# A new table of order for all engines in a fused attention and linear layer on eight cores

**Profile.** One profiled execution on the slowest core, in us unless ns is written; L12 is line 12 of the kernel. 1 busy time (PEld: TensorE's weight loads), 2 busy tenths in 40 slices (PEclk: granted clock), 3 DMA queues, 4 the chain that ended last, 5 costly groups with the idle time before them and its releaser, 6 DMA issues.

```text
span 376.5 us, 6188 instructions; the slowest of 8 cores (371.4 to 376.5 us)
## 1 busy us (share of the span) xinstructions
PE 337.1 (90%) x2112; PEld 226.1 (60%) x2112; DVE 292.6 (78%) x806; ACT 170.6 (45%) x410; POOL 110.6 (29%) x138
## 2 busy tenths in 40 slices
PE   0886678999999996999996999989999999899992
PEld 0565355665556744756754555443787888688881
DVE  2685649996984899879998869895799879974364
ACT  3651112845957724856616859685172410141000
POOL 0032050330202246320363284846222008320000
PEclk9999558899999998799997899966999999999998
DMA  7957963570065063561263485410581532110022
GB/s 197 301 163 119 172 254 87 195 139 6 0 89 161 38 88 113 141 88 57 38 108 86 141 169 148 141 32 25 173 319 45 167 133 74 55 45 0 7 106 111
DMA packets 16563, 42.65 MB, mean 113 GB/s; under 512 B 3852, under 2 KB 4236, under 8 KB 16532
## 3 DMA queue, kind: packets, MB, share of 16 engines
q1 hardware_dynamic: 16532, 42.26, 42.9%
HBM read 29.03 MB, written 6.35 MB: 94 GB/s over the span
## 4 chain that ended last, share of the span: by engine, by line
PE 68%; DVE 15%; issue 8%; DMA 3%; ACT 3%; SPq 1%; POOL 1%; DVEq 0%; ACTq 0%
PE ps L704 15%; PE ps L780 10%; PE ps L682 9%; PE ps L747 9%; PE ps L651 8%; DVE wst L1041 7%; PE ps L716 7%; PE ps L719 6%; DMA probs<-x_other 3%; ACT probs L819 2%; PE ps L759 2%; DVE wst L1053 1%; PE ps L640 1%; DVE absmax L992 1%; PE ps L769 1%
## 5 line engine op out<-in xcount | busy, mean ns | idle before, releaser
L966 DVE CUSTOM_DVE_ANT_0 unused<-ps,distance 128x256 bf16<-128x256 f32 (+2 forms) x192 | 104.6, 598 | 27.6 <-PE ps L682 27.0
L819 ACT ACTIVATE probs<-ps 128x512 f32<-128x512 f32 (+7 forms) x256 | 91.7, 418 | 25.2 <-PE ps L704 20.4
L682 PE MATMUL ps<-ks,qs 96*128 96x256 f32 (+2 forms) x192 | 75.7, 423 | 10.6 <-DVE mxf L966 6.2
L704 PE MATMUL ps<-qs,ks 116*128 116x512 f32 (+4 forms) x176 | 79.8, 465 | 2.9 <-ACT probs L819 1.7
L704 PEld LDWEIGHTS ps<-qs,ks 116*128 116x128 f32 x176 | 37.0, 211 | 35.3 <-ACT probs L819 31.1
L651 PE MATMUL ps<-xw,wqs 128*128 128x512 f32 x192 | 51.6, 407 | 7.3 <-DVE qst L950 4.0
L1199 POOL TENSOR_SCALAR_AFFINE_SELECT probs<-probs 128x256 f32<-128x256 f32 x64 | 27.2, 429 | 102.1 <-ACT probs L819 101.6
L682 PEld LDWEIGHTS ps<-ks,qs 96*128 96x128 f32 x192 | 41.1, 219 | 21.1 <-DVE mxf L966 10.6
L651 PEld LDWEIGHTS ps<-xw,wqs 128*128 128x128 f32 x192 | 36.9, 198 | 15.6 <-issue 4.5
L716 PE MATMUL ps<-probs,v 128*32 128x64 f32 (+7 forms) x512 | 43.8, 415 | 0.0
L719 PE MATMUL ps<-probs,ones 128*32 128x64 f32 (+7 forms) x512 | 42.5, 409 | 0.0
(11 more groups left out here) (121 smaller groups left out, 444.6 us busy)
## 6 DMA issues: line engine op xcount, KB each, us to landing
wst<-wf SPq DMA_DIRECT2D x13, 512.0 KB, 6.4
qs<-qst SPq DMA_DIRECT2D x24, 256.0 KB, 5.6
w_raw<-wq SPq DMA_DIRECT2D x8, 512.0 KB, 9.0
wf_d<-wst SPq DMA_DIRECT2D x8, 512.0 KB, 3.4
w_raw<-wo SPq DMA_DIRECT2D x8, 512.0 KB, 6.6
w_raw<-wf_d SPq DMA_DIRECT2D x8, 512.0 KB, 4.1
probs<-x_own SPq DMA_DIRECT2D x4, 512.0 KB, 7.6
probs<-x_other SPq DMA_DIRECT2D x4, 512.0 KB, 13.8
```

Of the source, the lines that this page charges most:

```text
L682: nc.tensor.matmul(mx_ps[use_of(g, m) % MXB][:, 0:keys], qs[0:3 * D, g % 2, h, q * P:(q + 1) * P], ks[0:3 * D, k0:k0 + keys], start=True, ...
L704: nc.tensor.matmul(o, ks[0:KR, n * P:(n + 1) * P], qs[0:KR, t % 2, h:h + heads, STEP * n:TQ], start=True, stop=True).then_inc(sc_done, 1)
L819: nc.scalar.activation(prob(n)[:, h, :], sc_ps[(t * SC + i) % SCB][:, at_col:at_col + N], ACT.Exp, scale=SLOPE[t * HPG + h]).then_inc(exp_ ...
L966: nc.vector.tensor_tensor_reduce(out=unused[:, m % 2, 0:keys], in0=mx_ps[use % MXB][:, 0:keys], in1=distance[:, d0:d0 + keys], scale=1.0, ...
```

**Timings so far.**

| | before |
|---|---|
| median of 2 runs | 380.74 us (380.42 to 381.06) |
| the profiled execution's own time | 378.24 us |
| its span, slowest core | 376.5 us (cores: 371.4 to 376.5) |
| granted TensorE clock, mean of that core | 0.928 |
| TensorE matmul busy | 337.1 us (90%) |
| VectorE busy | 292.6 us (78%) |
| ScalarE busy | 170.6 us (45%) |
| GpSimd busy | 110.6 us (29%) |

**Reference program.**

```python
# hidden_states x: (4, 1024, 1024); NUM_HEADS = 32, HEAD_DIM d = 32
qkv = x @ Wqkv                                   # 32 query heads, one key and one value head
scores = einsum('bqhd,bkd->bhqk', q, k) * d ** -0.5
scores = where(causal, scores + slopes[h] * (pos_k - pos_q), -1e30)
attn = einsum('bhqk,bkd->bqhd', softmax(scores), v).reshape(B, S, H)
x = layernorm(x + attn @ Wo)

scale = max(abs(weight in groups of 128)) / 7    # a group: 128 numbers of a row
w_q = clip(round(weight / scale), -8, 7) * scale
x = layernorm(x + (einsum('bsd,od->bso', x, w_q) + bias))
```

**Patch.** The table `TIMES` gets new numbers for every entry on SyncE, TensorE, ScalarE, VectorE and GpSimd; nothing else is edited. Instructions, buffers and waits are the same, and the order of the items on each engine follows the new numbers. Only the order of the numbers on one engine counts, not their size. An item of group g that stands at distance d (in groups) behind the first one gets the time beginning + factor * d. The pieces of a group span 0.65 of such units, its eight projection steps 0.735, its scores 0.80, and the 24 exact steps of a tile 0.69.

```diff
--- before.py
+++ after.py
--- before.py
+++ after.py
     "PE": {
         "project": {
-            1: (-0.1985, 0.0288), 2: (4.7549, 2.1825), 3: (11.1821, 0.6435), 4: (15.3749, 2.1997), 5: (32.9138, 0.8407),
-            6: (36.3078, 2.8621), 7: (50.4447, 0.8456),
+            1: (-13.022764, 5.167471), 2: (6.232085, 2.368109), 3: (8.158569, 0.709526), 4: (27.71791, 0.609045),
+            5: (55.753216, 0.303968), 6: (63.572253, 1.265746), 7: (84.599433, 7.57853),
         "piece": {
-            0: (4.4027, 1.0359), 1: (10.8093, 0.8402), 2: (12.4082, 0.5847), 3: (32.902, 0.704), 4: (36.5879, 1.0056),
-            5: (50.219, 0.7335), 6: (59.5166, 0.6869), 7: (63.8768, 0.7356),
+            0: (1.562125, 0.020504), 1: (7.893371, 0.820874), 2: (16.30434, 0.696891), 3: (55.035513, 0.634775),
+            4: (63.456124, 1.037476), 5: (84.53985, 0.822386), 6: (95.746992, 0.539595), 7: (101.043142, 0.728631),
         "turn_maxima": {
-            0: (5.2362, 0.0361), 1: (11.876, 0.2328), 2: (31.3055, 0.1198), 3: (34.3094, 0.4469), 4: (42.3161, 0.238),
-            5: (50.9613, 0.0371), 6: (61.2926, 0.2649), 7: (71.4332, 3.8519),
+            0: (6.690069, 0.942626), 1: (15.076782, 1.801448), 2: (47.241742, 1.164092), 3: (60.192782, 1.110015),
+            4: (67.474644, 1.43364), 5: (90.54377, 2.824357), 6: (100.357087, 3.242165), 7: (108.127661, 0.476133),
         "score": {
-            0: (10.8819, 0.523), 1: (12.4296, 0.4372), 2: (32.9183, 0.5162), 3: (36.5554, 0.7479), 4: (50.2563, 0.5242),
-            5: (59.5683, 0.4413), 6: (63.9576, 0.4937), 7: (93.3596, 3.1136),
+            0: (8.062277, 0.458529), 1: (16.359735, 0.501824), 2: (55.074946, 0.472553), 3: (63.477024, 0.730272),
+            4: (84.562887, 0.577667), 5: (95.73267, 0.405807), 6: (101.095343, 0.52316), 7: (128.534668, 8),
...
         "attended": {
-            0: (105.12, 1.7557), 1: (109.167, 0.0223), 2: (109.283, 2.3867), 3: (114.457, 4.1242), 4: (117.617, 6.1166),
-            5: (118.469, 0.1697), 6: (120.628, 0.2184), 7: (126.937, 1.8247),
+            0: (151.825413, 5.33567), 1: (156.34507, 0.152162), 2: (175.866869, 0.037703), 3: (180.640375, 5.075634),
+            4: (182.774558, 0.040559), 5: (184.699237, 4.37303), 6: (186.711803, 0.1366), 7: (203.577823, 0.075171),
         "turn_weights": {
-            0: (108.822, 1.0094), 1: (113.012, 4.6239), 2: (118.074, 2.6517), 3: (119.656, 7.8402), 4: (123.985, 1.2635),
-            5: (134.402, 0.2854), 6: (136.552, 0.02), 7: (138.046, 1.9728),
-        },
-        "turn_rows": {0: (115.144, 0.0597), 1: (120.979, 0.2787), 2: (130.958, 0.0697), 3: (136.337, 0.0216)},
+            0: (155.575284, 3.867926), 1: (162.21148, 0.056668), 2: (184.513821, 1.732819), 3: (185.479434, 2.868402),
+            4: (195.571995, 0.161736), 5: (206.33538, 0.147023), 6: (207.903622, 0.812405), 7: (214.410387, 1.007434),
+        },
+        "turn_rows": {0: (182.275453, 0.760095), 1: (185.896868, 0.479117), 2: (207.199255, 0.086921), 3: (209.154651, 2.223672)},
         "linear": {
-            0: (125.322, 0.1053), 1: (134.5, 5.7913), 2: (137.696, 0.0659), 3: (139.546, 1.5695), 4: (142.793, 0.0438),
-            5: (146.332, 0.6657), 6: (176.75, 0.0707), 7: (184.11, 0.3333),
+            0: (197.167051, 0.458596), 1: (207.897463, 8), 2: (213.832169, 3.437353), 3: (216.308226, 0.122126),
+            4: (221.765293, 0.088912), 5: (235.457542, 0.823697), 6: (264.212565, 0.086285), 7: (289.740779, 8),
...
     "DVE": {
         "take_piece": {
-            0: (-9.5581, 0.0249), 1: (10.7656, 0.7637), 2: (50.8054, 0.0212), 3: (57.6858, 0.2258), 4: (78.5791, 0.3355),
-            5: (96.3962, 0.3979), 6: (111.897, 0.0476), 7: (118.932, 0.0658),
+            0: (-22.953806, 1.662638), 1: (11.251424, 1.23121), 2: (79.06911, 0.670231), 3: (85.939288, 0.029545),
+            4: (113.648243, 0.961686), 5: (133.655222, 0.097866), 6: (161.716594, 0.028154), 7: (172.621246, 0.385729),
         "split_maxima": {
-            0: (-7.4701, 0.2465), 1: (29.826, 0.1032), 2: (54.6455, 0.2801), 3: (63.6604, 0.0317), 4: (83.0166, 1.0476),
-            5: (98.5895, 0.2474), 6: (117.62, 1.8976), 7: (119.394, 0.3713),
+            0: (-3.820874, 0.633562), 1: (33.774052, 0.663549), 2: (80.102294, 6.720149), 3: (91.300502, 0.084591),
+            4: (123.557108, 0.024817), 5: (147.303192, 7.254818), 6: (167.568675, 1.924595), 7: (177.786451, 1.665435),
...
         "group_maxima": {
-            0: (0.0369, 3.3412), 1: (1.6602, 0.33), 2: (2.5094, 0.464), 3: (10.8778, 7.835), 4: (11.0916, 0.0298),
-            5: (11.3496, 0.1122), 6: (26.2756, 0.143), 7: (27.3471, 8),
+            0: (-17.418425, 0.592895), 1: (-1.278968, 0.140849), 2: (8.830328, 0.225116), 3: (11.533119, 0.919913),
+            4: (11.736775, 0.057312), 5: (24.543927, 0.398553), 6: (29.704633, 0.155169), 7: (32.070172, 0.02),
...
         "exact_step": {
-            0: (50.8819, 0.2827), 1: (63.2502, 3.0566), 2: (84.7777, 0.0623), 3: (100.855, 0.2106), 4: (129.105, 0.123),
-            5: (129.462, 0.6021), 6: (139.997, 1.2056), 7: (161.356, 0.1751),
+            0: (79.911867, 1.925761), 1: (86.241534, 1.062432), 2: (123.637463, 0.153951), 3: (147.102811, 0.486031),
+            4: (180.466437, 0.367053), 5: (184.58443, 0.372777), 6: (201.335542, 0.038256), 7: (224.485585, 0.424599),
...
```

More of the change, by code:

```diff
@@ L182 @@
         "put_queries": {
-            1: (-15.0594, 0.1576), 2: (22.8665, 0.0384), 3: (30.6016, 0.1862), 4: (52.0027, 0.0686), 5: (72.0576, 0.1359),
-            6: (85.8769, 0.046), 7: (102.821, 0.1313),
+            1: (-42.539876, 0.736524), 2: (32.53353, 0.105116), 3: (41.906916, 0.318825), 4: (71.143463, 4.634472),
+            5: (109.845622, 1.153519), 6: (131.006594, 0.082772), 7: (154.83903, 0.043835),
         },
         "put_maxima": {
-            0: (5.6237, 0.1403), 1: (23.4305, 0.1838), 2: (31.2158, 2.4178), 3: (52.1643, 1.1946), 4: (79.9793, 0.0235),
@@ L188 @@
-            5: (88.9102, 0.6499), 6: (103.563, 3.6754), 7: (120.203, 0.0273),
+            0: (-2.988231, 1.407435), 1: (34.439477, 0.182688), 2: (43.830812, 4.455886), 3: (80.307306, 0.477894),
+            4: (113.390298, 0.976772), 5: (133.03199, 0.021816), 6: (165.464876, 0.032954), 7: (185.076643, 0.174099),
         },
         "load_wq": {
-            2: (-21.6018, 0.0556), 3: (-10.1324, 0.3347), 4: (4.2944, 6.6197), 5: (12.2759, 0.0994), 6: (35.9003, 0.1246),
-            7: (50.0321, 5.1079),
+            2: (-52.717985, 0.188881), 3: (-37.438585, 1.209349), 4: (-4.686389, 0.188823), 5: (8.389131, 0.492272),
@@ L193 @@
+            6: (50.949349, 4.965895), 7: (56.023953, 1.877361),
         },
         "load_w": {
[3 rows of a table removed]
[4 rows of a table added]
         },
         "store_w": {
-            0: (56.4033, 5.4492), 1: (83.2923, 0.3205), 2: (113.727, 0.1543), 3: (118.091, 2.4446), 4: (133.737, 1.81),
-            5: (140.512, 0.5553), 6: (144.897, 0.0903), 7: (162.213, 0.3163),
+            0: (88.859899, 0.158627), 1: (123.970409, 0.798611), 2: (176.050433, 3.771656), 3: (193.013499, 0.041579),
+            4: (211.786171, 0.380664), 5: (238.280299, 0.674921), 6: (249.436955, 1.657868), 7: (251.57505, 5.28577),
@@ L209 @@
-            5: (116.104, 0.9687), 6: (126.208, 0.1342),
+            0: (35.847153, 8), 1: (56.534876, 0.998858), 2: (117.827026, 0.042342), 3: (126.13718, 1.116079),
+            4: (152.76965, 0.664387), 5: (177.054568, 0.128932), 6: (186.592546, 1.145219),
         },
         "put_reciprocals": {
-            0: (31.0846, 0.4216), 1: (54.355, 0.9541), 2: (80.9829, 0.0333), 3: (93.4337, 0.451), 4: (104.181, 0.5196),
-            5: (123.217, 1.461), 6: (126.764, 4.1047),
+            0: (45.83702, 0.26211), 1: (83.54255, 1.75095), 2: (125.755669, 0.546535), 3: (151.643311, 4.901695),
@@ L214 @@
+            4: (169.509996, 1.367687), 5: (180.547825, 1.2254), 6: (194.020793, 0.030492),
         },
         "get_reciprocals": {
-            0: (38.3716, 5.3321), 1: (60.7435, 0.0272), 2: (95.0077, 0.0214), 3: (104.804, 0.1478), 4: (114.132, 2.3588),
-            5: (125.121, 0.0569), 6: (130.214, 2.47),
-        },
-        "load_bias": {None: (154.298, 7.4638)},
-        "load_rows": {0: (132.024, 0.0452), 1: (136.876, 0.2849), 2: (143.107, 0.1061), 3: (146.889, 0.5787)},
+            0: (55.06601, 0.40329), 1: (91.475669, 0.244548), 2: (135.598576, 2.773913), 3: (170.878171, 0.716602),
@@ L221 @@
+            4: (184.894729, 0.068639), 5: (192.876582, 0.409527), 6: (206.290284, 1.803394),
+        },
+        "load_bias": {None: (236.949485, 1.215605)},
+        "load_rows": {0: (215.347512, 0.288594), 1: (221.764597, 0.02), 2: (230.122596, 0.327547), 3: (234.298827, 0.333025)},
         "load_back": {
-            0: (130.847, 3.1833), 1: (131, 0.0237), 2: (143.852, 0.0329), 3: (147.462, 1.3017), 4: (149.274, 1.6824),
-            5: (154.164, 2.5305), 6: (155.813, 0.2996), 7: (172.45, 4.2843),
```

(102 more changed lines are left out.)

19 lines of the change are left out of this document (4 added, 15 removed), and 14 rows, old and new, of the table TIMES.

**Estimate beforehand.** Behind the start VectorE was taken to bound the kernel (37.43 of 40 us busy from 120 to 160). 380.7 - 3.0 (start) - 2.7 (middle) = 375 us, 363 to 388 in 8 of 10 cases.

**After the run.** Change in run time: -3.2%.

The kernel with the new table takes 367.71 us (median; 366.18 to 370.34) against 380.07 us (378.36 to 381.75) in the same set of runs: a ratio of 0.9682, 95% interval 0.9649 to 0.9714, so some 12.1 us or 3.2% faster. The profiled execution's span falls from 376.5 to 364.5 us.

A forecast was written before the change was run, and what follows sets the result against it.

The forecast's parts named there:

- The start: Group 0 on TensorE: all pieces ahead of projection 2, maxima turned near 55.7 us against 58.73, 3.0 us earlier.
- The middle: Stretches behind the start, bounded by VectorE: may win or lose a few us; 2.7 us off as middle estimate.
- the winning change: Split of group 2 among tile 0's exact steps instead of behind them: on the winning side, no size of its own.
- The way to a slower result: Splits of groups 3 and 5 behind more exact steps: scores 5.2 and 3.8 us later, 389.7 us; over 2% slower 0.16.
- The finish: Attended, turned rows and weights, linear at the end: nearly the same order in both tables, priced at zero.

**Why the prediction had the direction right and the size wrong.**

**The main cause.** In the old order TensorE mixed the projection of a later group's queries into the pieces and scores that it exchanges with VectorE, and then had too little to do while VectorE quantized; in the new order that projection is one block behind the exchange. The traces are lined up here by the turn of the maxima, one short matmul of TensorE for each group. From the turn of group 2 to that of group 4 the kernel gained 5.2 us of the 12.1 us in all (55.6 us to 50.5, on every core alike). With two projections mixed in again and all else new, that stretch took 53.6 us and the kernel lost 4.0 us. Two smaller causes stand beside it. With the old start put back, the kernel lost 3.2 us. With VectorE's rounding of one tile put ahead of the exact steps (its quantizing steps) of the next, it lost 2.9 us; GpSimd's work then fell on those steps. The three losses make 10.1 us, but each is known only to 2 or 3 us, and that they simply add was not shown.

With the whole old order of TensorE put back and all else new, none of the gain was left (381.0 us, a ratio to before of 1.0052, where the new order has 0.9682). That does not show that TensorE's order carries all of it: from the turn of group 4 to that of group 6 that run still took 2.1 us less than the old kernel, but from the turn of group 2 to that of group 4 it took 1.9 us more, and behind the turn of group 6 it took 3.6 us more. Part of that is misfit of the old order to the new ones, as TensorE waited 6.1 us for queries from VectorE, against 4.0 in the old kernel.

**Why a block of projection pays.** Mixed with the pieces and scores, projection 5 made TensorE the slower engine there: VectorE took the 24 pieces of the group beside it in 15.7 us (116.7 to 132.4), against 12.6 us (112.5 to 125.1) when TensorE did pieces and scores alone. Mixed into the otherwise new order it was 15.7 us again. Then VectorE had 15 us of exact and rounding steps, and TensorE only 8 us of values (sums of another group) to do meanwhile. So each engine waited in turn. As one block of 5.6 us the projection instead runs while VectorE is already at its exact steps. In before TensorE was busy 6.29 us of the ten from 140 to 150 at a clock of 0.90, and in the next ten full but at 0.76; with the blocks put into the old order it was busy 9.31 us, at a clock of 1.00 in both.

**The start was priced right for the slowest core.** The prediction put the first turn of maxima at 55.7 us and the gain at 3.0 us, from moving all pieces of group 0 ahead of projection 2; the trace shows the turn at 55.39 us, 3.3 us earlier, and taking the old start into the new order cost 3.2 us. The price is that of the slowest core's trace. On three cores of before, GpSimd had the projection's weights ready by 45.6 us at the latest, against 49.1 on the slowest, and the first turn came at 54.2 to 54.5 us without the move; what the move does is to bring the late cores to where these stood (54.1 to 55.4 us on all eight in after).

**The middle was sized wrong: this is the step that failed.** For the stretches that VectorE bounds, the prediction took 2.7 us off as a middle estimate that no row was behind. The two traces show 0.9, 5.2 and 2.8 us there, 8.9 us in all. Two things were left unread. One was that the projections changed their place: the tables show it, and the old trace shows TensorE idle for 3.7 of the 10 us behind the values of that stretch; 3.2 of the 5.2 us went when they were mixed again. The other was GpSimd. The prediction held that a gain can come only from waits and from work at a low TensorE clock; but VectorE's own work became shorter too, 287.7 us busy instead of 292.6 with the same instructions. One row was taken as the price of eight exact steps, 2.18 us, while the same trace has eight of them in 6.77 us beside four GpSimd operations. In the stretch from 120 to 160 us, which VectorE was said to bound with 37.43 us busy, eight steps took 4.7 us beside GpSimd (five in 3.31, three in 1.37), and the same eight 2.33 us in the new order. How the rest of the 8.9 us divides between the two was not measured.

**The reason given for a gain there did not hold.** The split of group 2's maxima (a VectorE step that its scores wait for), moved among the exact steps of tile 0, was named as the winning change. It did come sooner, 0.3 us behind its turn instead of 2.2. But TensorE has 8 us of work there (the sums with the values of the group ahead), and the first scores came 8.7 us behind the turn instead of 9.0; the stretch up to that turn, from the turn of group 1, took 25.8 us in both traces.

**The way to a slower result did not come about.** It was said that the splits of groups 3 and 5, standing deeper in the exact steps, would hold their scores back by 5.2 and 3.8 us. In the trace of after the blocks have moved the turns that the splits wait for: the turn of group 3 stands at 129.75 us and its split follows at 131.72, and the split of group 5 follows 0.3 us behind its turn. Moving the two splits beside the blocks in the old order left the gain as it was (ratio 0.9935, against 0.9915 with the blocks alone).

**The finish was rightly priced at zero.** From the turn of group 6 to the last matmul it took 153.4 us before and 153.5 after.

**What fell on the way.** One idea was that a few moves from the new table would bring most of the gain into the old one. The two blocks alone gave 0.85% (376.7 us against 379.6); with the splits, and then with the start beside them, no more could be told. With three further moves that kept GpSimd off the exact steps these did get short, yet the kernel took 380.8 us (ratio 0.9983): ScalarE's old order has a copy of output weights ahead of the exponentials, the copy now waited 4.95 us for its load, and TensorE waited 5.62 us for the exponentials. VectorE's new order with all other engines old made the kernel 4.7% slower. So no engine's column of the table was shown to pay by itself. What stays open is the rest, some 2 us if the three losses add, what TensorE's new order would do with all others old, and what VectorE's old order would do with all others new; neither was tried.

**What to carry to other kernels.**

With queues worked in order on five engines, compare two orders by where each engine's own work stands while another is busy: here the work that TensorE can do alone paid behind its exchange with VectorE, not mixed into it. Read the price of a VectorE step at every place where it runs, with GpSimd's rows beside it, since the same eight steps may take 2.2 or 6.8 us. Test parts of a schedule by taking them out of the new one; put into the old one they meet queues that were ordered for something else. An engine's whole order exchanged for the old one tells less, as it also breaks what fitted. And look at all cores: here one part of the gain was on every core, and another only on the cores that were late.

**What the runs showed of the hardware.**

An exact step on VectorE, which reads two tensors in SBUF, took 0.27 us alone (eight in 2.18 us) and 0.85 us (eight in 6.77 us) beside four GpSimd operations that took 5.19 us in all; 2.18 and 5.19 add to 7.37 us, so the two engines came near to working one after the other. The Trainium skill, page "SBUF — State Buffer", section "SBUF: two separate sides", says that VectorE and GpSimd share one pair of ports as an exclusive lock: of a VectorE operation with two SBUF inputs and a GpSimd operation that reads SBUF, whichever starts first holds it for the whole instruction, and the other blocks. The trace agrees nearly, as 6.77 us is 0.6 us short of the sum.

A wait of TensorE may cost more than its length: in before it was busy 6.29 of the ten us from 140 to 150, and from 150 to 160 it was busy throughout at a granted clock of 0.76 on average, where 1.00 is full speed. With the hole filled by the block (9.31 us busy), the clock was 1.00 in both stretches. Over the eight cores it was 0.66 to 0.90 in the first stretch of before. With the block six cores had 1.00 in both stretches, while two had 0.83 and 0.88 in the first though they were as busy, so the wait is not all that sets it.
